# First attention of a vision tower: the order of maxima, scores and value products within a pair of units

## What was changed

Within each pair the second score step no longer has a "max" ahead of it: the pair goes max, exp, exp, max, pv, pv. The third "max" that the pairs 0 and 1 had is now a second "max" directly behind another one in the pairs 1 and 3. All 16 maxima of a block still lie in the pairs 0 to 6, and pair 7 has none. The instructions, their number and their buffers are the same.

```diff
+import itertools
 ...
         for p in range(PAIRS):
-            for u in (2 * p, 2 * p + 1):
-                i = next(ahead, None)
-                if i is not None:
-                    steps.append(("max", g + 1, i))
-                steps.append(("exp", g, u))
-            if p < 2:
-                i = next(ahead, None)
-                if i is not None:
-                    steps.append(("max", g + 1, i))
+            i = next(ahead, None)
+            if i is not None:
+                steps.append(("max", g + 1, i))
+            steps += [("exp", g, 2 * p), ("exp", g, 2 * p + 1)]
+            for i in itertools.islice(ahead, 2 if p in (1, 3) else 1):
+                steps.append(("max", g + 1, i))
             if g or p:
                 before = divmod(g * PAIRS + p - 1, PAIRS)
                 steps += [("pv", before[0], 2 * before[1]), ("pv", before[0], 2 * before[1] + 1)]
```

## The program it belongs to

```python
Q = einsum('bsd,ed->bse', x, Wq) + bq      # K and V likewise
attn = einsum('bse,bte->bst', Q, K) / sqrt_d
for n, T in enumerate((24.0, 720.0)):
    bias = bias + beta[n] * cos(two_pi * absdiff / T)
scores = softmax(attn + bias[None], axis=-1)
return einsum('bst,bte->bse', scores, V)
```

## Where the time went without the edit

| what | value |
|---|---|
| median time | 2918.96 us |
| profiled execution: its own time, span of its trace | 2918.93 us, 2917.1 us |
| TensorE busy over the span | 2562.7 us, 88% |
| TensorE, VectorE, ScalarE, GpSimd busy in 298 to 1058 us, the 16 blocks of this stage | 731.5, 358.6, 244.0, 525.5 us of 760 |
| granted TensorE clock in that stretch | 1.00 |
| value products L513, whole stage | 1024 matmuls, 247.7 us busy |
| one addition on GpSimd, L593 | 2352 ns |
| one reduction of `max_ps` on VectorE, L637 | 1224 ns |

### Profiler output for the unedited kernel

How to read it: one execution, slowest core, us unless ns; L and a number is a source line. 1 busy time by engine, 2 the same in 40 slices (tenths; PEclk the granted TensorE clock), 3 DMA queues, 4 the chain that set the end, 5 groups by cost and what they waited for, 6 DMA issues and landing times. The chain is left out here.

```text
span 2917.1 us, 37203 instructions
## 1 busy us (share of the span) xinstructions
PE 2562.7 (88%) x14606; PEld 971.6 (33%) x14606; DVE 1812.4 (62%) x2758; ACT 1280.0 (44%) x1484; POOL 969.2 (33%) x748
## 2 busy tenths in 40 slices
PE   7028999999999996999967789999999999869998
PEld 0013333333333333333345543333333333233332
DVE  1966444444444425666565668999888885038887
ACT  3022333333333333555423466666666666743332
POOL 1933766766767671000014882100000001110000
PEclk9998999999999996999978799999999999969999
DMA  7000000000000001000000000000000000010000
GB/s 121 6 22 1 1 1 1 1 1 1 1 1 1 1 1 29 1 1 1 1 11 9 1 1 1 1 1 1 1 1 1 1 1 1 1 31 4 8 8 11
DMA packets 36967, 21.10 MB, mean 7 GB/s; under 512 B 31791, under 2 KB 35631, under 8 KB 36341
## 3 DMA queue, kind: packets, MB, share of 16 engines
q1 hardware_dynamic: 36794, 18.73, 3.3%
HBM read 16.02 MB, written 2.49 MB: 6 GB/s over the span
## 5 line engine op out<-in xcount | busy, mean ns | idle before, releaser
L1137 DVE TENSOR_REDUCE at_mx<-at_max_ps 128x1 f32<-128x512 f32 (+3 forms) x1152 | 669.8, 640 | 137.1 <-PE at_max_ps L989 85.8
L1066 ACT ACTIVATE at_probs<-at_exp_ps 128x1024 f32<-128x1024 f32 (+3 forms) x576 | 523.7, 951 | 264.4 <-PE at_exp_ps L1011 204.9
L593 POOL TENSOR_TENSOR at_total<-at_total,at_probs 128x1024 f32<-128x1024 f32 x224 | 527.0, 2352 | 223.6 <-ACT at_probs L554 206.5
L637 DVE TENSOR_REDUCE at_mx<-at_max_ps 128x2 f32<-128x1024 f32 x256 | 313.4, 1224 | 341.8 <-PE at_max_ps L475 340.4
L554 ACT ACTIVATE at_probs<-at_exp_ps 128x1024 f32<-128x1024 f32 x256 | 262.3, 1025 | 552.3 <-PE at_exp_ps L503 551.1
L989 PE MATMUL at_max_ps<-at_KT,at_QT 96*128 96x512 bf16 (+3 forms) x1152 | 369.0, 369 | 4.2 <-DVE at_mx L1137 3.5
L1011 PE MATMUL at_exp_ps<-at_QT,at_KT 99*128 99x512 bf16 (+3 forms) x1152 | 332.5, 366 | 6.6 <-ACT at_probs L1066 5.0
L1401 PE MATMUL moe_up<-XT,moe_w 64*128 64x512 f32 x1280 | 332.4, 634 | 2.7 <-DVE moe_hidden L1537 2.4
L1544 DVE TENSOR_TENSOR moe_hidden<-moe_hidden,moe_gate_ps 128x1024 f32<-128x1024 f32 (+1 forms) x152 | 253.3, 1666 | 113.1 <-ACT moe_hidden L1482 101.5
L1026 PE MATMUL at_o_ps<-at_probs,at_V 128*32 128x512 f32 (+3 forms) x2304 | 289.3, 574 | 11.9 <-ACT at_probs L1066 11.7
L1109 POOL TENSOR_TENSOR at_heads<-at_heads,at_rec 128x1024 f32<-128x1024 f32 x16 | 30.4, 1903 | 742.9 <-DVE at_rec L1155 742.7
(11 more groups left out here) (263 smaller groups left out, 2991.9 us busy)
## 6 DMA issues: line engine op xcount, KB each, us to landing
x_rows<-x_rows_dram SPq DMA_DIRECT2D x8, 504.0 KB
x_chan<-x_chan_dram SPq DMA_DIRECT2D x2, 1024.0 KB
x_rows<-x_rows_dram SPq DMA_DIRECT2D x4, 512.0 KB
out_dram<-U SPq DMA_DIRECT2D x16, 128.0 KB, 1.8
moe_w<-moe_w_dram SPq DMA_DIRECT2D x3, 576.0 KB
moe_w<-moe_w_dram SPq DMA_DIRECT2D x2, 704.0 KB
at_QT<-at_nm_turned SPq DMA_DIRECT2D x48, 4.0 KB
tap_weights_tok<-wd_scratch SPq DMA_DIRECT2D x4, 144.0 KB, 3.1
```

What stands on the lines that cost most here:

```text
L593: pool.tensor_tensor(block_sum, block_sum, probs[:, n % PROBS, :, :], ALU.add).then_inc(total_step, 1)
L637: dve.tensor_reduce(mx[:, g % 2, s, cp, :], max_ps[:, :, :], AX.X, ALU.max).then_inc(max_read, 1)
L1066: act.activation(probs[:, units % PROBS, :, c0:QB], exp_ps[slot % 2][:, :, c0:QB], ACT.Exp, scale=HD ** -0.5).then_inc(slot_done, 1)
L1137: dve.tensor_reduce(mx[:, n % 2, h * SUB + s, c:c + 1], max_ps[maxes % MAX_BUFS][:, 0:keys], AX.X, ALU.max).then_inc(max_read, 1)
```

## A guess before measuring

The prediction took TensorE to bound this stage, idling mostly while maxima wait for the previous reduction. From 2919 us it took 7 for fewer stalls and added 10 for waits at the turn: 2922 us, 2908 to 2944 in 8 of 10 cases.

## On the chip

Run time stayed within half a per cent, up by 0.3%.

The changed kernel takes 2926.84 us, the median of 20 runs (2919.46 to 2934.52); the kernel before took 2918.38 us beside it (20 runs, 2913.23 to 2924.36). The ratio is 1.003 with a 95% interval of 1.0021 to 1.0038: slower, by 8.5 us between the medians or 0.3%. The profiled execution has a span of 2925.0 us, 7.9 us more than before.

The account below looks back on a forecast made before the run.

Parts of the forecast that it names:

- The stalls of the maxima: On TensorE: nine stalls of about 0.40 us go, two of 1.49 come; 0.4 to 0.5 us a block saved.
- this case: At the turn: no further cast is caught behind a GpSimd addition, and the kernel takes 2912 us.
- The wait at the turn: TensorE's turn waits about 0.7 us, 10 us in all, if one more cast is caught behind a GpSimd addition.
- a margin of about 0.85 us: Between the third cast's end and the turn's start: 1.93 us shrinks to about 0.85, the last maximum coming later.
- the likeliest case: At the turn: one more cast is caught behind an addition of 2.35 us, and the kernel takes 2922 us.
- The way named as the strongest to a clearly slower kernel: Two more casts caught, each behind its own addition: the turn waits about 3 us every block, 2958 us in all.

## Afterwards

### Why the prediction was right, and which terms were too small

The main cause of the outcome: the new order takes 0.54 us a block off TensorE's waits, and a new wait of 0.93 us at the turn takes that back and 0.39 us more, since the split of the maxima on VectorE is held behind additions on GpSimd. A block is 512 queries, worked off in eight pairs of score steps; the split is the chain of three casts and two subtractions that breaks the row maxima of the next block into three bfloat16 parts, and the turn is the step in which TensorE transposes these parts. Over the 14 blocks between the first and the last of these turns 0.39 us make 5.4 us, and 1.7 us more come in the last block. The kernel went from 2918.4 to 2926.8 us.

**The stalls of the maxima.** The prediction said that two maxima start at least 2.36 us apart, so that nine stalls of about 0.40 us go and two of 1.49 us come, 0.4 to 0.5 us a block. This was right, and a little too small (0.54): with one addition on GpSimd held until the split of the maxima was done, so that the turn did not wait, the changed order took 52.50 us a block against 53.03, and the whole kernel 2912.66 us, where the prediction gave 2912 for this case. What ate most of the gain were the two maxima that follow each other directly: with score steps put between them again a block fell by 1.29 us, and the kernel took 2907.29 us, ratio 0.9956.

**The wait at the turn.** The prediction said that the last maximum comes one score step later, that this leaves the turn a margin of about 0.85 us, and that one more cast held behind an addition uses it up and makes the turn wait 0.7 us. That the turn waits because the split is held behind additions was right. The term was too small, 0.7 us where the trace shows 0.93 us, 3.5 us more over 15 blocks, and the operations that were held are others. No further cast was held: before the change two casts were (0.67 and 2.25 us, where 0.18 is free), and after it none, but both subtractions (2.24 and 2.36 us, where 0.17 is free), since the casts now slip into the gaps between additions. The number of held operations stayed at two. The split, from its first cast to the end of the third, grew from 3.57 to 5.30 us because the first of the two now waits for a whole addition and not for the end of one. That is 1.73 us more, and 1.73 - 0.85 = 0.88 us is nearly the wait. That 0.7 us came so near is in part luck: the prediction gives no working for it, and by its own figures one more cast held for 2.25 us in place of 0.18 would have made 2.07 - 0.85 = 1.22 us.

The later place of the last maximum alone costs nothing: with one addition on GpSimd held the maximum stood in the same place, the split took 1.02 us, and the turn did not wait. Putting back the old order in the last pair that has maxima also took the wait away (52.91 us a block, 2916.64 us, ratio 0.9986). With the same hold of an addition in the kernel before, the split was 2.1 us shorter, and the kernel gained nothing (ratio 1.000), since nothing waited for the split there.

The Trainium skill states this in "SBUF — State Buffer", section "Who interferes with whom": VectorE and GpSimd share a pair of ports by an exclusive lock that is held for a whole instruction; on VectorE an operation with two SBUF inputs contends with a GpSimd instruction that reads SBUF, and a cast can contend when it runs in a mode that uses two ports. The traces agree for both kinds: 2.25 us for a cast before, 2.24 and 2.36 us for the subtractions after, 0.16 to 0.19 us for either when no addition held it. In which mode the casts ran, no trace shows.

**What the sum lacked.** The prediction had no term for the last block. There the granted clock of TensorE fell to 0.50 for about 3.4 us after the turn, and the block took 1.7 us longer. In the six profiled runs, one of each kernel, this came with the wait at the last turn and only with it: the changed kernel and the one with its maxima spread in the pairs 1 and 3 have both, and the four others, the kernel before among them, have neither. No run changed the clock alone, so that the wait is what brings the fall is likely and not shown.

The terms then are -0.75 us up to the turn at the end of the first block (314.72 against 315.47 us), 14 blocks with 0.39 us each, and 1.7 us: 6.4 us at the end of the stage, and the traces show 6.4 (its last addition to the output at 1113.18 against 1106.75). The first block gained, though its turn waits too, because the clock rose from 0.50 to 1.00 earlier in it, at about 265.7 us where it was 268.1 before. This moment differs between the other profiles as well, in kernels of both orders, so it is not put down to the change. The spans differ by 7.9 us and the medians by 8.5. The stages behind have the same instructions, and in these two profiles the rest is again the clock, in a later stage: one matmul came 5.61 us later than before (1632.78 against 1627.17), and another 3.1 us behind it 7.74 us later (1638.02 against 1630.28); between them the granted clock was 1.00 before and 0.52 in the mean after. Whether the medians differ for the same reason is open, as single runs of either kernel spread by 11 to 15 us.

**The time.** 2922 us was forecast as the likeliest case, and 2926.84 us measured, in the range of 2908 to 2944. Of the 4.9 us between them the known terms make 4.2: the 3.5 us at the turn and the 1.7 us of the last block, less about 1 us by which the saving was larger than forecast (0.54 us a block, 8 us in all, instead of 7). The rest lies within the spread of the runs. The way named as the strongest to a clearly slower kernel, two more casts held behind an addition each and a wait of 3 us, did not occur: the third cast started at 421.31, after the end of one addition (421.24) and ahead of the next (421.39), and took 0.19 us.

### What to carry to other kernels

When a consumer is a short chain of tiny operations on VectorE, look at what GpSimd runs at that moment: an operation of 0.17 us can last as long as the GpSimd instruction it meets, and it looks busy, not idle. Reordering another engine shifts which operation meets which addition, so work out the margin of such a chain with the holds in it, for every operation that can be held; or keep GpSimd away for the microsecond that the chain needs. Where a single buffer sets a least distance between two steps (2.36 us here), spread the steps evenly: two short waits of 0.40 us cost less than one of 1.49.

### What the hardware showed beside that

The same split of the maxima, three casts and two subtractions on VectorE, took 1.02 us with no addition of GpSimd beside it, 3.57 us before (416.01 to 419.58), and 5.30 us after the change, with the same instructions. Which of its operations is held depends on tenths of a microsecond: before the change the first cast started 0.61 us ahead of the end of an addition (416.01 against 416.62) and was held, after it 0.05 us behind the end of one (416.20 against 416.15) and was free, and the subtraction behind it met the next addition. The other surprise is the clock in the last block: idle times of 0.85 and 0.97 us on either side of a turn, with no maximum to fill the place, were followed by the lower level, 0.50, in two kernels; 0.97 us alone was not in four, by one profile of each.
